# A graph-attention kernel: the adjacency mask added in PSUM by a matmul, not by GpSimd

### What is the reference?

```python
def _gat_heads(x, adj, W, a):
    O = W.shape[-1]
    Wh = jnp.einsum('bnf,hfo->bhno', x, W)
    f1 = jnp.einsum('bhno,ho->bhn', Wh, a[:, :O])
    f2 = jnp.einsum('bhno,ho->bhn', Wh, a[:, O:])
    e = f1[:, :, :, None] + f2[:, :, None, :]
    e = jnp.where(e > 0, e, LEAKY_ALPHA * e)              # 0.01
    e = jnp.where(adj[None, None] > 0, e, NEG_INF)        # -1e9
    attn = jax.nn.softmax(e, axis=-1)
    return jnp.einsum('bhnm,bhmo->bhno', attn, Wh)
...
x = _layernorm(x + _L0_gnn_ref(x, adj, L0_gnn_W, L0_gnn_b), axis=-1)
h = jax.nn.elu(_gat_heads(enc_inputs, adj, W_heads, a_heads))
h = jnp.transpose(h, (0, 2, 1, 3)).reshape(B, N, -1)
out = jax.nn.elu(_gat_heads(h, adj, W_out[None], a_out[None])[:, 0])
ffn = jnp.maximum(out @ w1 + b1, 0.0) @ w2 + b2
```

### What does the change do?

The mask becomes a bfloat16 tile. Each logits bank first gets the mask by a matmul with a bfloat16 identity, which opens the accumulation; the logits' own matmul then adds to it and closes it. GpSimd's two mask functions go, and the row maxima wait for the leaky maxima directly. For a masked entry the leaky step now sees the mask too, so its value becomes 0.01 times the mask value plus logit, in place of the mask value plus the leaky logit.

```diff
-        mask = sb("mask", [P, N])
+        mask = sb("mask", [P, N], BF16)
...
             def z2_products(q):
                 if not q.there():
                     return
+                ps = bank[Z2_BANK]
+                nc.tensor.matmul(ps[:, 0:2 * N], identb[:, :], mask[:, :].unsqueeze(1).to_broadcast([P, 2, N]),
+                                 start=True, stop=False)
                 after(pe, S["t2"], q, 3)
-                ps = bank[Z2_BANK]
-                nc.tensor.matmul(ps[:, 0:2 * N], t2_left[:, :], t2_right[:, :, :], start=True, stop=True)\
+                nc.tensor.matmul(ps[:, 0:2 * N], t2_left[:, :], t2_right[:, :, :], start=False, stop=True)\
                     .then_inc(S["z2"], 1)
...
             def z_products(p, b):
                 if not p.there():
                     return
+                ps = bank[Z_BANK[b]]
+                if p.off == 0 and b == 0:
+                    pe.wait_ge(S["mask"], 1)
+                nc.tensor.matmul(ps[:, :], identb[:, :], mask[:, :].unsqueeze(1).to_broadcast([P, H, N]),
+                                 start=True, stop=False)
                 after(pe, S["t1"], p, H + 1)
-                ps = bank[Z_BANK[b]]
-                nc.tensor.matmul(ps[:, :], t1_left[:, b], t1_right[:, b], start=True, stop=True)\
+                nc.tensor.matmul(ps[:, :], t1_left[:, b], t1_right[:, b], start=False, stop=True)\
                     .then_inc(S["z"], 1)
...
-                    after(dve, S["mk2"], q)
+                    after(dve, S["lm2"], q)
...
-                    after(dve, S["mk1"], p, 2, b + 1)
+                    after(dve, S["lm1"], p, 2, b + 1)
...
-            def mask1(p, b):
-                if p.there():
-                    after(pool, S["lm1"], p, 2, b + 1)
-                    nc.gpsimd.tensor_tensor(att[:, b], att[:, b], mask[:, :].unsqueeze(1).to_broadcast([P, H, N]),
-                                            ALU.add).then_inc(S["mk1"], 1)
-
-            def mask2(q):
-                if q.there():
-                    after(pool, S["lm2"], q)
-                    nc.gpsimd.tensor_tensor(att2[:, :, :], att2[:, :, :],
-                                            mask[:, :].unsqueeze(1).to_broadcast([P, 2, N]),
-                                            ALU.add).then_inc(S["mk2"], 1)
...
-                mask1(t.back(2), 0)
-                mask1(t.back(2), 1)
                 h_low(t.back(3), 0)
                 x1_low(t.back(2))
                 d_low(t.back(5))
-                mask2(t.back(4))
```

More of the change, by code:

```diff
@@ L231, in graph_layers @@
             adj_in c_in w0_in w12_in heads_in heads_t_in wo_in wo_t_in w_hi w_lo wa_p wao_p wa wao
-            mask_ones ident0 ident ad0 ad1 ad2 ad3 ad_done db
+            mask mask_ones ident0 ident ad0 ad1 ad2 ad3 ad_done db
             x_hi x_lo x_db ax ax_hi ax_lo b v0 bn0 mv0 ve0 rs0 x1 x1_hi x1_lo x1b c x1t f f_sb
-            s1a s1b s1c s1d s1 s1t t1 z l1 lm1 mk1 nm1 e1 rc1 pn pt pt_hi pt_lo
+            s1a s1b s1c s1d s1 s1t t1 z l1 lm1 nm1 e1 rc1 pn pt pt_hi pt_lo
             y y_hi y_lo h h_e h_u h_v h_hi h_lo g g_hi f2
-            s2a s2b s2c s2d s2 s2t t2 z2 l2 lm2 mk2 nm2 e2 rc2 pt2 pt2_hi pt2_lo o ov oe ou o_sb vb
+            s2a s2b s2c s2d s2 s2t t2 z2 l2 lm2 nm2 e2 rc2 pt2 pt2_hi pt2_lo o ov oe ou o_sb vb
             tr ot_hi ot_lo d1 relu d_hi d_lo d2 yv bn1 mv1 ve1 rs1 q r bn2 mv2 ve2 rs2 out
@@ L814, in _ @@
             nc.vector.reduce_sum(deg[:, :], adj_f, AX_X).then_inc(S["ad1"], 1)
-            nc.vector.tensor_scalar(mask[:, :], adj_f, 0.0, MASKED, ALU.is_le, ALU.mult)
+            nc.vector.tensor_scalar(mask[:, :], adj_f, 0.0, MASKED, ALU.is_le, ALU.mult)\
+                .then_inc(S["mask"], 1)
             dve.wait_ge(S["ad1"], 1)
```

### What did one profiled run look like?

How to read it: one execution, slowest core, us unless ns; L and a number is a source line. 1 busy time by engine, 2 the same in 40 slices (tenths; PEclk the granted TensorE clock), 3 DMA queues, 4 the chain that set the end, 5 groups by cost and what they waited for, 6 DMA issues and landing times.

```text
span 1909.8 us, 41299 instructions
## 1 busy us (share of the span) xinstructions
PE 1736.3 (91%) x13376; PEld 1638.7 (86%) x13440; DVE 1758.1 (92%) x3602; ACT 1431.2 (75%) x3849; POOL 1524.3 (80%) x2005
## 2 busy tenths in 40 slices
PE   6899998999999998998999999999998989999994
PEld 6798898888888898898888888888888988988984
DVE  3789998989989999998999989899898999999995
ACT  3687777778778777777878778778777878878772
POOL 4688887878878788787888878788787888888873
PEclk7899999999999999999999999999999999999996
DMA  4000000000000000000000000000000000000000
GB/s 157 7 12 24 23 13 24 23 13 23 23 12 23 13 23 24 12 23 24 12 24 23 16 20 23 13 23 23 12 23 23 12 23 23 12 23 13 12 12 17
DMA packets 40800, 41.90 MB, mean 22 GB/s; under 512 B 2752, under 2 KB 40384, under 8 KB 40640
## 3 DMA queue, kind: packets, MB, share of 16 engines
q1 hardware_dynamic: 40640, 39.47, 6.8%
HBM read 22.69 MB, written 16.78 MB: 21 GB/s over the span
## 4 chain that ended last, share of the span: by engine, by line
DVE 59%; PE 22%; issue 14%; ACT 3%; POOL 1%; DVEq 0%; DMA 0%; SPq 0%; POOLq 0%; ACTq 0%; another core or an unknown queue 0%
PE bank L304 7%; DVE elu L864 7%; DVE out_sb L1056 6%; DVE x L924 6%; PE bank L306 6%; PE bank L305 6%; DVE y_lo L889 5%; DVE nm L1001 4%; DVE r_sb L1030 3%; DVE oe L987 3%; DVE pt_lo L852 3%; DVE bn L894 3%; DVE att L996 2%; DVE v L913 2%; DVE g_lo L942 2%
## 5 line engine op out<-in xcount | busy, mean ns | idle before, releaser
L1151 POOL TENSOR_TENSOR h_lo<-hv,h_hi 128x512 fp32r<-128x512 f32 x256 | 338.8, 1323 | 56.3 <-ACT h_hi L648 56.2
L304 PE MATMUL bank<-y_hi,w_hi 128*128 128x256 f32 x1024 | 303.8, 297 | 72.2 <-DVE v L913 72.2
L304 PE MATMUL bank<-wo_hi,h_hi 128*128 128x258 f32 x1024 | 300.4, 293 | 0.0
L306 PE MATMUL bank<-wo_hi,h_lo 128*128 128x258 f32 x1024 | 293.9, 287 | 0.0
L305 PE MATMUL bank<-wo_lo,h_hi 128*128 128x258 f32 x1024 | 292.1, 285 | 0.0
L305 PE MATMUL bank<-y_lo,w_hi 128*128 128x256 f32 x1024 | 288.7, 282 | 0.0
L306 PE MATMUL bank<-y_hi,w_lo 128*128 128x256 f32 x1024 | 288.6, 282 | 0.0
L304 PEld LDWEIGHTS bank<-y_hi,w_hi 128*128 128x128 f32 x1024 | 194.7, 190 | 89.3 <-DVE v L913 84.5
L663 ACT ACTIVATE y_hi<-bank 128x512 fp32r<-128x512 f32 x256 | 147.2, 600 | 88.6 <-PE bank L306 85.7
L642 ACT ACTIVATE elu<-bank 128x512 f32<-128x512 f32 x256 | 153.0, 598 | 79.7 <-PE bank L306 74.8
L305 PEld LDWEIGHTS bank<-wo_lo,h_hi 128*128 128x128 f32 x1024 | 199.8, 195 | 3.3
(11 more groups left out here) (163 smaller groups left out, 6412.9 us busy)
## 6 DMA issues: line engine op xcount, KB each, us to landing
x_in<-in_x SPq DMA_DIRECT2D x64, 256.0 KB, 2.8
out_x<-out_sb SPq DMA_DIRECT2D x64, 256.0 KB, 2.9
x1b<-in_w_heads_t SPq DMA_DIRECT2D x1, 1024.0 KB, 7.6
heads_in<-in_w_heads SPq DMA_DIRECT2D x1, 1024.0 KB, 9.5
hv<-in_w_t SPq DMA_DIRECT2D x1, 512.0 KB, 5.8
hv<-in_w_out_t SPq DMA_DIRECT2D x1, 512.0 KB, 5.5
out_sb<-in_w_out_t SPq DMA_DIRECT2D x1, 512.0 KB, 6.9
elu<-in_w SPq DMA_DIRECT2D x2, 256.0 KB, 8.1
```

The costliest lines, as they stand in the source:

```text
L304: nc.tensor.matmul(ps, a_hi, b_hi, start=start, stop=False)
L306: return nc.tensor.matmul(ps, a_lo, b_hi, start=False, stop=stop)
L1151: nc.gpsimd.tensor_tensor(h_lo[:, hc].rearrange("p c b n -> p c (b n)"), hv[:, h % 2], plain(h_hi[:, hc]).rearrange("p c b n -> p c (b n)" ...
```

### How fast was the old version?

| | |
|---|---|
| median of three runs | 1910.32 us (1909.86 to 1912.96) |
| span of the profiled execution | 1909.8 us |
| TensorE matmul busy | 1736.3 us (91%) |
| VectorE busy | 1758.1 us (92%) |
| ScalarE busy | 1431.2 us (75%) |
| GpSimd busy | 1524.3 us (80%) |
| chain of work that ended last | VectorE 59%, TensorE 22%, issue 14%, ScalarE 3%, GpSimd 1% |

### Faster or slower?

Run time went down by 3.5%.

With the change the kernel takes 1843.12 us (1842.26 to 1845.23) against 1911.46 us before, a ratio of 0.9649 with a 95% interval of 0.9635 to 0.9662.

What follows compares the result with a forecast made beforehand. The prediction took VectorE, delayed beside GpSimd, as the bound. TensorE's lost wait less the matmuls, 0.99 - 0.60 = 0.4 us per pair, gave 25 us in 64 pairs: 1910 - 25 = 1885 us, range 1850 to 1922.

Steps and rivals of the forecast that it cites:

- VectorE is bound and loses time beside GpSimd: VectorE's elu and out_sb scalings: VectorE limits the kernel; elu takes 0.85 us beside the mask add, 0.40 us later.
- The three matmuls cost 0.60 us of TensorE per pair: Added mask matmuls of 512, 512 and 256 columns: 0.24 + 0.24 + 0.12 us per pair, 38 us over 64 pairs.
- TensorE's wait of 0.99 us for v goes: TensorE's standstill until VectorE writes v: v comes about 1 us earlier, so the 0.99 us per pair goes.
- VectorE passes one GpSimd operation sooner at out_sb: VectorE's out_sb scalings: reached earlier, they may get ahead of one GpSimd operation, gaining up to 1.2 us.
- From there TensorE sets the pace: Loop after v's wait goes: TensorE becomes the limit, with its own 0.60 us more per pair.
- The way to the other side: Mask matmuls ahead of h products: all 38 us pass into the loop, 29 us come back, 1919 us; slower given 0.21.

### Why the time fell by 68 us, and where the prediction went wrong

**The main cause.** GpSimd's two mask adds of 128x512 per pair ran beside VectorE's in-place elu scalings of 128x512, and such a scaling takes 0.39 to 0.43 us when GpSimd has no large operation and, in the kernel before, 0.7 to 1.4 us beside the add. VectorE set the pace of the loop, so part of the delay passed into every step, which is the distance between two starts of VectorE's v, the operation that TensorE's next products wait for. The median step fell from 27.97 to 26.88 us. With the adds put back onto tiles that nobody reads, beside the mask matmuls, the kernel took 1900.01 us in place of 1843.12, which is 57 of the 68 us; the adds in their old place in the data path gave 1899.51 us, no more. With GpSimd busy for the same 2.77 us, but on powers of 128x2 elements, the kernel took 1843.66 us. So it was neither the add's place in the chain nor GpSimd's time, but its reading and writing of whole tiles in SBUF beside VectorE. The other 11 us do not hang on the adds, since the time stays that much below the kernel before when the adds come back; they lie at the turns of the loop, told at the end of this part.

The Trainium skill's page "SBUF — State Buffer", section "Who interferes with whom", says that VectorE and GpSimd share one pair of SBUF ports, and that VectorE's `tensor_scalar` in a two-port mode and a GpSimd operation exclude each other, while a VectorE operation with at most one SBUF input outside those modes does not meet GpSimd. The trace agrees: over the whole run the mean elu scaling fell from 699 to 437 ns, and hv, of the same size with one input in PSUM and one in SBUF, stayed at 692 ns. The page also says that the pair is held for the whole instruction; the run with the powers differs from that, since two elu scalings of 0.43 us lay inside 2.77 us of powers, so for these small operations the rule does not hold here.

**"VectorE is bound and loses time beside GpSimd": right.** VectorE's busy time fell by 87 us with the same operations: 67 us on elu, 29 on out_sb and 10 on x, summed by group; the sums count overlapping operations twice. One reading of rows was off: the prediction took two out_sb scalings of 256 columns together for no dearer than one clamp of 0.40 us, but one of them alone takes 0.41 us where GpSimd does nothing.

**"The three matmuls cost 0.60 us of TensorE per pair": right, 0.56 us by the starts.** Added to the old kernel, with the adds left in their place, they left the step at 28.02 us against 27.97; the distance between TensorE's starts at the wait for v shrank from about 1.55 to 1.10 us, so most of them fell into that wait. Once that wait is gone they count nearly in full: without them the step is 26.37 us in place of 26.88.

**"TensorE's wait of 0.99 us for v goes": it went, but the term was too small, and this is the step that failed.** The prediction put the whole gain at this wait less the matmuls, 0.99 - 0.60 = 0.4 us per pair. The 0.99 us came from one pair, the first behind a turn of the loop, which has the shortest wait of every four. The next pair of the kernel before reads as follows:

```profile
1038.55 0.28 PE L306 MATMUL bank<-y_hi,w_lo 128*128 128x256 f32 x1
1040.11 0.40 PE L304 MATMUL bank<-y_hi,w_hi 128*128 128x256 f32 x1 [1.28 <-DVE v L913]
1040.35 0.28 PE L305 MATMUL bank<-y_lo,w_hi 128*128 128x256 f32 x1
```

The bracket counts from the end of the matmul before, 0.28 us after its start, but without a wait the next one starts after 0.12 us. What the wait takes from the pace is therefore 1040.11 - 1038.55 - 0.12 = 1.44 us. Over 48 pairs in mid-run the distance is 1.50 us in the mean before and 0.12 after, so 1.38 us less. The sum with the right size is 1.38 - 0.56 = 0.82 us per pair, 52 us in 64 pairs. In the steps that are no turns, in which the 1.09 us was measured, the distance is 1.57 us in the mean before and 0.12 after, and the next matmul starts 0.23 us behind the one that waited (0.24 in the rows above) where it starts 0.12 behind it after the change: 1.45 + 0.11 - 0.56 = 1.00 us. The last 0.1 us is spread over many small distances and stays open.

**"VectorE passes one GpSimd operation sooner at out_sb": in part.** The mean scaling there fell from 1131 to 903 ns, 0.46 us per pair of two scalings, not up to 1.2. Before, the first scaling of most pairs lay beside GpSimd's x_lo (0.97 us in the mean of mid-run) and the second beside d_lo (1.38 us); after, beside h_lo (0.47 us) and x_lo (1.39 us). So VectorE came one GpSimd operation sooner, but the second scaling still waits.

**"From there TensorE sets the pace": right.** The chain is TensorE's at 85%, and taking 0.56 us of matmuls away shortens the step by 0.51.

**The way to the other side, 1919 us because the matmuls stand ahead of products that ScalarE and VectorE wait for: it did not happen.** With adds and matmuls both, the kernel took 1899.51 us, 13 us less than before. Its step was no shorter.

**What the prediction did not have: the turns of the loop.** The loop's code holds four steps, and at the turn, where it starts over, TensorE stands still for about 2 us. The 13 us lie there. In the 12 turns of the profiled executions the granted clock fell to 0.5 nine times before and five times with adds and matmuls both, at about 1.6 us each: 6 us. A turn without the low clock took 30.0 us before and 29.3 with both, 8 us in 12 turns: behind a turn the distance at the wait for v fell from 1.28 to 0.12 us, elsewhere only from about 1.55 to 1.10. The steps that are no turns took a little of that back. In the same way the turns gave 17 of the 69.5 us between the profiled spans before and after the change, 8 of them by the clock (nine turns against four). Why the clock fell at fewer turns is open.

### What carries over to other kernels?

When the same VectorE operation has two lengths in a trace, look what GpSimd runs beside the long one: moving an elementwise operation of whole tiles from GpSimd to TensorE gave VectorE 87 us here, for 36 us of TensorE that had been waiting anyhow. Judge such a move by what the neighbour's traffic costs the engine that sets the pace, not by the moved operation's own wait, which was 2.7 us in all here (row maxima of both layers waiting for GpSimd). And read a wait's worth as the distance between starts less the usual distance, over several pairs; one bracket of one pair gave 0.99 where 1.38 was lost.

### What did the runs show of the hardware?

GpSimd operations are not alike to VectorE: an add of 128x512 that takes 1.4 us lengthens a VectorE scaling of 128x512 in SBUF from 0.43 to between 0.7 and 1.4 us, and powers of 128x2 that run for 2.77 us leave it at 0.43.

At some turns of the loop TensorE's granted clock is 0.5, that is 1.2 in place of 2.4 GHz, for 3.4 us; ahead of each it had stood still for about 2 us. Not every such standstill is followed by it: 9 of 12 in the profile before and 4 of 12 after, each worth about 1.6 us. The runs do not tell which turns are hit.
